# Adding both routed rows of a token to x on VectorE instead of summing them on GpSimd first

## The chip, the cores and the metric

The kernel runs on one core of one Trainium2 chip. The metric is the device time of one execution in microseconds (us): 355.01 as the median of three runs, which lie between 354.5 and 357.74. Engines are named as the profile does: PE is TensorE, DVE is VectorE, ACT is ScalarE, POOL is GpSimd, SP is SyncE (here it only issues DMAs).

## The reference

x has 1024 tokens of 256 numbers. It passes through two layers, each an attention and then a mixture of experts, always added to x with a gate:

```python
x = x + jnp.tanh(g_xattn[0]) * _L0_xattn_ref(_layernorm(x, axis=-1), ctx_2048)
x = x + jnp.tanh(g_ffn[0]) * _L0_ffn_ref(_layernorm(x, axis=-1), ...)
x = x + jnp.tanh(g_xattn[1]) * _L1_xattn_ref(_layernorm(x, axis=-1), ctx_2048, ctx_2048)
x = x + jnp.tanh(g_ffn[1]) * _L1_ffn_ref(_layernorm(x, axis=-1), ...)
```

The first "attention" is a product of values rounded to 8 bits; the second is a softmax attention of 8 heads. A mixture sends each token through one shared expert and through two of eight routed experts. Its result for a token is therefore the shared result plus two routed results, and x receives

```python
out = shared + first_routed + second_routed
x = x + tanh(g_ffn) * out
```

The routed results already carry the weight of their expert. The sum may be made in any order up to rounding: tanh(g) times the sum of both, added once, or tanh(g) times each, added one after the other.

## The kernel before, in words

The 1024 tokens lie in 8 tiles (NT) of 128 tokens; `x[:, i, :]` is tile i, 128 partitions by 256 numbers. Every engine has its own program, written out in its own order, and the programs meet at semaphores. An instruction that waits holds back all that stands behind it on its engine. `do(...)` in the DVE program marks an instruction on the semaphore `dve_step` and then waits for it (`settle`), so what follows runs only after the result is written.

A mixture runs in PE: first the tiles through the shared expert, then the routed tiles. For these POOL gathers token rows by index (L391) and scatters each routed result (L399) into a table `yd` in DRAM, so that the two results of one token lie side by side. In layer 0 the shared expert of the last two tiles comes after the routed ones (the "late" tiles, `add_late`, L1274). When all results are scattered, SP fetches the table back with four DMAs of 512 KB each (`load_pairs`, L310), two tiles in each; the semaphore `y_loaded[j]` tells that tiles 2j and 2j+1 are there. They land in `pairs`, where `pairs[:, i, 0, :]` and `pairs[:, i, 1, :]` are the first and the second routed result of tile i (in the rows `pairs` stands as `tmp`, whose memory it is).

Then POOL sums the two (`sum_pairs`, L426) and counts on `pairs_summed`, and DVE adds gate times sum to x (`receive`, L1366). There are two such places.

After layer 0: DVE's `prepare(i)` (L1378) is `receive` and then the statistics of the tile for the layer norm (`statistics`, L933). DVE prepares tiles 0 and 1, adds the second late tile, computes their scale (`rstd`), normalises them (L988) and thereby starts the attention on PE. Tiles 2 to 7 are then prepared among the first steps of the attention, in the order that L1417 to L1426 write out: `maximum(u)` (L1383) takes the largest scores of half a tile for ACT's exponentials (L595), `drain(u)` (L1390) copies transposed probabilities out of PSUM for PE. Then `rstd` and normalise follow for tiles 2 and 3, on which PE's scores (L869) for tile 2 wait (`q_normed`). POOL sums tiles 0 and 1, waits until tiles 0 and 1 are normalised (`q_normed`, L438), and sums the others; its next work is the attention's results (L442). PE meanwhile runs filler transposes (`stay_busy`, L630): four on each of the first two sums (L852), eight when the variance is there, then scores and transposes (L880).

At the end of layer 1: POOL sums tiles 0 to 6. DVE receives tiles 0 to 5; then it adds the first routed result of tile 7, receives tile 6, and adds the second routed result of tile 7 (`last_tile`, L1462). After each finished tile (`x_final`) SP issues a store of 128 KB (L324).

Of the kernel before, what the change touches and what calls it, by code (L numbers as in the profile page):

```python
# [27 lines left out]
NT = B * S // P  # L28
# [24 lines left out]
ALU = mybir.AluOpType  # L53
# [4 lines left out]
class Steps:  # L58
# [5 lines left out]
    def mark(self, ins):  # L64
        ins.then_inc(self.sem, 1)
        self.n += 1

    def settle(self):
        self.eng.wait_ge(self.sem, self.n)

    def do(self, ins):
        self.mark(ins)
        self.settle()
# [51 lines left out]
def build(nc, A):  # L125
    ctx = ExitStack()
    with ctx:
        def sb(name, shape, dt=F32):
            return ctx.enter_context(nc.sbuf_tensor(name, shape, dt))

        def sem(name):
            return ctx.enter_context(nc.semaphore(name))
# [5 lines left out]
        x = sb("x", [P, NT, D])  # L138
# [12 lines left out]
        first = [tmpA[:, i * D:(i + 1) * D] for i in range(2)]  # L151
# [3 lines left out]
        def carve(n):  # L155
# [14 lines left out]
        pairs = tmp[:, :].rearrange("p (i k d) -> p i k d", i=NT, k=TOPK)  # L170
# [3 lines left out]
                  for v in (xT[:, :, :].rearrange("p k t -> p (k t)"), quant[:, :].bitcast(F32))]  # L174
# [62 lines left out]
        q_normed, s_psum, negmax_ready, exp_done, pT_psum, pT_by_dve, pT_by_act = (  # L237
            sem(n) for n in ("q_normed", "s_psum", "negmax_ready", "exp_done", "pT_psum", "pT_by_dve", "pT_by_act"))
# [2 lines left out]
        var_ready, sqrt_ready, rstd_ready, xn_ready = (  # L241
            sem(n) for n in ("var_ready", "sqrt_ready", "rstd_ready", "xn_ready"))
        x_final, out_stored = sem("x_final"), sem("out_stored")
        pairs_summed = sem("pairs_summed")

        L = [Layer(0, A["h0"], sem, W0, xnd[0], yd[0], tg[:, 2:3], False, NT - 2, 0, 3,
                   (9, 16, 22, 27), (25, 28)),
             Layer(1, A["h1"], sem, W1, xnd[1], yd[1], tg[:, 3:4], True, NT, 1, 5,
                   (5, 11, 17, 23, 27, 28), (20, 25, 27, 29))]
# [80 lines left out]
        def _(pool):  # L330
            g = nc.gpsimd
# [70 lines left out]
            def dispatch(l):  # L402

                store_rows(l)
                split_gates(l)
                pool.wait_ge(l.slots_ready, 1)
                pool.wait_ge(l.rows_stored, 32)
                for t in range(l.early, l.early + AHEAD):
                    gather(l, t)

            def routed(l):

                last = last_of(pool, l)

                def where_rows(t):

                    return pool.If(last > t // 2 - 1) if t // 2 > l.fewest else nullcontext()

                for t in range(l.early, l.early + ROUTED):
                    if t + AHEAD < l.early + ROUTED:  # L420
                        with where_rows(t + AHEAD):
                            gather(l, t + AHEAD)
                    with where_rows(t):
                        scatter_back(l, t)

            def sum_pairs(l, first, last):  # L426

                for i in range(first, last):
                    pool.wait_ge(l.y_loaded[i // 2], 16)
                    g.tensor_tensor(pairs[:, i, 0, :], pairs[:, i, 0, :], pairs[:, i, 1, :], ALU.add  # L430
                                    ).then_inc(pairs_summed, 1)

            dispatch(L[0])
            routed(L[0])


            sum_pairs(L[0], 0, 2)
            pool.wait_ge(q_normed, 2)  # L438
            sum_pairs(L[0], 2, NT)
            for i in range(NT):  # L440
                pool.wait_ge(attn_ready, i + 1)
                g.tensor_tensor(x[:, i, :], x[:, i, :], attn[i % 2], ALU.add).then_inc(attn_added, 1)  # L442

            dispatch(L[1])
            routed(L[1])
            sum_pairs(L[1], 0, NT - 1)


        @block.scalar
# [177 lines left out]
        def _(pe):  # L627
            mm, tr = nc.tensor.matmul, nc.tensor.transpose

            def stay_busy(n):  # L630


                for _ in range(n):
                    tr(ps[0][:, 0:P], ident[:, :], ident[:, :])  # L634
# [214 lines left out]
            mixture(L[0])  # L849


            for i in range(2):  # L852
                pe.wait_ge(pairs_summed, i + 1)
                stay_busy(4)
            pe.wait_ge(var_ready, 3)
            stay_busy(8)

# [67 lines left out]
        def _(dve):  # L925
            v = nc.vector
            steps = Steps(dve, dve_step)
            do, mark, settle = steps.do, steps.mark, steps.settle
# [437 lines left out]
            def receive(l, i):  # L1366

                dve.wait_ge(l.shared_added, l.early)
                if i >= l.early:
                    dve.wait_ge(l.late_added, i - l.early + 1)  # L1370
                dve.wait_ge(pairs_summed, l.n * NT + i + 1)
                return v.scalar_tensor_tensor(x[:, i, :], pairs[:, i, 0, :], l.tg, x[:, i, :], ALU.mult, ALU.add)

            dve.wait_ge(tables_ready, 1)
            mixture(L[0])
# [2 lines left out]
            def prepare(i):  # L1378

                do(receive(L[0], i))  # L1380
                statistics(i)
# [77 lines left out]
            statistics(NT - 1)  # L1459

            mixture(L[1])
            def last_tile(k):  # L1462

                return v.scalar_tensor_tensor(x[:, NT - 1, :], pairs[:, NT - 1, k, :], L[1].tg, x[:, NT - 1, :],
                                              ALU.mult, ALU.add)

            for i in range(NT - 2):
                receive(L[1], i).then_inc(x_final, 1)
            dve.wait_ge(L[1].y_loaded[(NT - 1) // 2], 16)
            mark(last_tile(0))  # L1470
            receive(L[1], NT - 2).then_inc(x_final, 1)
            settle()
            last_tile(1).then_inc(x_final, 1)


# [49 lines left out]
```

## Time and profile before

| What | us |
|---|---|
| median of three runs | 355.01 |
| the profiled execution, its own time | 355.23 |
| its span, first to last instruction | 353.5 |
| PE busy | 270.8 |
| DVE busy | 194.2 |
| ACT busy | 121.1 |
| POOL busy | 105.0 |

A timeline row gives the start from the beginning of the span, the time of the instruction (or of a merged group, with xN), engine, line, operation, output<-inputs with their shapes and, in brackets, how long the engine sat idle just before and what ended that. Instructions of one engine overlap a little at their ends, so the next one can start before the first is over. "issue" is time in which an engine waited for nothing that the profile shows. In the rows of stretches the clock is the granted TensorE clock, where 1.00 is 2.4 GHz and 0.50 is 1.2 GHz.

### The profile page before, as it was taken

The numbers are of one execution on the slowest core, as the hardware profiler recorded it, in microseconds if no ns is written. First come the engines' busy times: TensorE is split into PE (matmuls) and PEld (weight loads), VectorE is DVE, ScalarE is ACT, GpSimd is POOL, SyncE is SP. The second block draws the span as 40 slices with busy tenths as digits, with TensorE's granted clock in tenths as the row PEclk, the third lists the DMA queues.
The fourth block names the chain that finished last, engine by engine and source line by source line (L and its number), as shares of the span: only waits on it lengthen the run. The fifth ranks groups of instructions, "written<-read, shape, count | busy, mean of one in ns | idle before, by whom it ended". The sixth has DMA issues, their size and how long they took to land.

```text
span 353.5 us, 5254 instructions
## 1 busy us (share of the span) xinstructions
PE 270.8 (77%) x1533; PEld 191.3 (54%) x1533; DVE 194.2 (55%) x504; ACT 121.1 (34%) x339; POOL 105.0 (30%) x142
## 2 busy tenths in 40 slices
PE   0106468989999999999748789986887799999600
PEld 0004345677777777777536466765654566666400
DVE  2899867942333333333389487775488244444433
ACT  2572463222112112211236287885421233322100
POOL 3000520152345444322250010101110636674442
PEclk9999999999999999999955699999999999999965
DMA  6999990011022122101600000000300212232172
GB/s 214 433 425 416 429 374 36 0 57 51 30 67 68 61 65 70 46 33 48 231 21 1 2 0 3 2 0 2 121 0 1 65 55 89 92 99 66 64 278 94
DMA packets 9697, 37.22 MB, mean 105 GB/s; under 512 B 2752, under 2 KB 3776, under 8 KB 8384
## 3 DMA queue, kind: packets, MB, share of 16 engines
q1 hardware_dynamic: 4464, 24.70, 17.5%
q0 software_dynamic: 4224, 12.06, 10.5%
q8 instruction: 19, 0.31, 0.4%
q10 hardware_dynamic: 976, 0.02, 0.2%
q14 instruction: 14, 0.11, 0.1%
HBM read 28.66 MB, written 8.13 MB: 104 GB/s over the span
## 4 chain that ended last, share of the span: by engine, by line
PE 44%; DVE 18%; issue 14%; POOL 9%; DMA 7%; ACT 4%; SPq 0%; POOLq 0%; DVEq 0%; ACTq 0%
PE score L730 15%; PE bank L749 9%; POOL yd L399 5%; PE score L869 5%; PE bank L880 4%; DMA tmp<-yd 3%; PE bank L892 3%; PE bank L738 2%; POOL rows L391 2%; DMA x<-in_x 2%; DVE quant L931 2%; DVE tmp L931 2%; PE bank L760 2%; DMA yd<-tmp,goes_to 1%; ACT tmp L595 1%
## 5 line engine op out<-in xcount | busy, mean ns | idle before, releaser
L730 PE MATMUL score<-W,tmp 128*128 x232 | 79.6, 479 | 0.0
L749 PE MATMUL bank<-W,tmp 128*128 (+1 forms) x260 | 64.6, 380 | 0.0
L399 POOL DMA_INDIRECT yd<-tmp,goes_to x38 | 37.5, 987 | 69.2 <-DVE tmp L1311 68.9
L1304 DVE COPY tmp<-bank 128x384 f32<-128x384 f32 (+1 forms) x38 | 18.8, 495 | 70.2 <-PE bank L738 70.1
L730 PEld LDWEIGHTS score<-W,tmp 128*128 128x128 f32 x232 | 41.2, 190 | 18.8 <-issue 6.9
L749 PEld LDWEIGHTS bank<-W,tmp 128*128 128x128 f32 x260 | 45.5, 191 | 4.3
L391 POOL DMA_INDIRECT rows<-xn,comes_from x38 | 36.7, 965 | 33.3 <-DVE comes_from L1271 22.3
L532 ACT ACTIVATE tmp<-score 128x341 f32<-128x341 f32 (+1 forms) x34 | 14.7, 433 | 61.5 <-PE score L730 61.5
L595 ACT ACTIVATE tmp<-score,negmax 128x256 f32<-128x256 f32 x64 | 29.6, 490 | 6.8 <-DVE negmax L1387 6.2
L525 ACT ACTIVATE tmp<-bank 128x256 f32<-128x256 f32 x38 | 14.6, 383 | 44.1 <-PE bank L760 44.1
L730 PE MATMUL score<-W,xT 128*128 128x341 f32 (+1 forms) x80 | 27.8, 486 | 0.0
L869 PE MATMUL score<-ctx_n,rows 32*128 32x256 f32 x128 | 20.8, 483 | 8.5 <-ACT tmp L595 5.2
L738 PEld LDWEIGHTS bank<-ident,tmp 128*128 128x128 f32 x130 | 17.0, 141 | 16.2 <-issue 9.3
L738 PE MATMUL bank<-ident,tmp 128*128 128x128 f32 x130 | 22.8, 274 | 0.0
L442 POOL TENSOR_TENSOR x<-x,rows 128x256 f32<-128x256 f32 x8 | 6.0, 753 | 53.7 <-DVE rows L1409 53.7
L931 DVE TENSOR_TENSOR tmp<-score,tmp 128x341 f32<-128x341 f32 (+1 forms) x34 | 16.3, 479 | 9.9 <-ACT tmp L532 9.8
L1387 DVE TENSOR_REDUCE negmax<-score 128x4 f32<-128x1024 f32 x16 | 19.5, 1217 | 2.8 <-PE score L869 2.7
L869 PEld LDWEIGHTS score<-ctx_n,rows 32*128 32x128 f32 x128 | 12.8, 226 | 13.1 <-issue 7.2
L880 PE MATMUL bank<-ident,tmp 128*128 128x128 f32 x128 | 19.2, 298 | 0.8 <-ACT xT L604 0.8
L730 PEld LDWEIGHTS score<-W,xT 128*128 128x128 f32 x80 | 14.9, 190 | 7.5 <-issue 3.3
L880 PEld LDWEIGHTS bank<-ident,tmp 128*128 128x128 f32 x128 | 15.1, 151 | 5.9 <-issue 4.4
L634 PE MATMUL score<-ident 128*128 128x128 f32 x66 | 12.7, 355 | 5.6 <-DVE small L931 3.2
(178 smaller groups left out, 367.0 us busy)
## 6 DMA issues: line engine op xcount, KB each, us to landing
W<-in_w SPq DMA_DIRECT2D x4, 2132.0 KB, 21.9
W<-in_w SPq DMA_DIRECT2D x4, 1408.0 KB, 38.4
tmp<-yd SPq DMA_DIRECT2D x8, 512.0 KB, 5.4
xn<-rows POOLq DMA_DIRECT2D x4, 512.0 KB, 3.5
W<-in_w SPq DMA_DIRECT2D x1, 1066.0 KB, 10.7
ctx_t<-in_ctx_t SPq DMA_DIRECT2D x2, 512.0 KB, 6.2
x<-in_x SPq DMA_DIRECT2D x2, 512.0 KB, 8.3
ctx_n<-in_ctx_n SPq DMA_DIRECT2D x1, 1024.0 KB, 30.6
```

The lines of the kernel that those rows point to most:

```text
L391: g.indirect_dma_start(out=xg[j % AHEAD], out_offset=None, in_=l.rows, in_offset=bass.IndirectOffsetOnAxis(ap=comes_from[:, j:j + 1], axis ...
L399: g.indirect_dma_start(out=l.yd, out_offset=bass.IndirectOffsetOnAxis(ap=goes_to[:, j:j + 1], axis=0), in_=yrow[j % RING], in_offset=None) ...
L532: s.activation(sU[t % 2][:, 0:l.hidden], ps[2 * (t % 2)][:, 0:l.hidden], ACT.Silu, scale=scale).then_inc(l.silu_done, 1)
L595: last = s.activation(probs[u % 2][:, n, :], ps[u % 2 * 2 + n // 2][:, n % 2 * S:(n % 2 + 1) * S], ACT.Exp, bias=negmax[u % 2][:, n:n + 1] ...
L730: last = mm(ps[bank][:, 0:n], tokens, cols(w, k * l.per_kb + at, n), start=(k == 0), stop=(k == KB - 1))
L738: last = tr(ps[5][:, c * P:(c + 1) * P], hbuf[t % 2][:, c * P:(c + 1) * P], ident[:, :])
L749: last = mm(bank, hT[t % 2][:, c, :], cols(w, l.down + c * D, D), start=(c == 0), stop=(c == C - 1))
L869: last = mm(ps[h][:, t * S:(t + 1) * S], xn[r, i, t * P:(t + 1) * P], keys[r, i * S:(i + 1) * S], start=True, stop=True)
L880: last = tr(ps[4 + n][:, k * S + t * P:k * S + (t + 1) * P], probs[u % 2][:, 2 * n + t, k * P:(k + 1) * P], ident[:, :])
L931: return v.tensor_tensor(out, a, b, op)
L1304: v.tensor_copy(hT[t % 2][:, 0:l.chunks, :].rearrange("p c t -> p (c t)"), ps[5][:, 0:l.chunks * P]).then_inc(l.hT_by_dve, 1)
L1387: v.tensor_reduce(negmax[u % 2][:, :], score[:, u % 2 * 2:u % 2 * 2 + 2, :].rearrange("p h (t s) -> p (h t) s", t=2), AX.X, ALU.max, negat ...
```

## The change

POOL's `sum_pairs` and its semaphore go, with POOL's wait for `q_normed`. `receive` waits for the fetched pairs themselves and adds to x first the one routed result and then, after that add has been written, the other, each with the gate. It does so for all tiles of both layers, so `last_tile` goes and layer 1 ends with `receive` for tiles 0 to 7 in order. PE's fillers after layer 0 hang on the first two fetches, eight on each.

```diff
-            def sum_pairs(l, first, last):
-
-                for i in range(first, last):
-                    pool.wait_ge(l.y_loaded[i // 2], 16)
-                    g.tensor_tensor(pairs[:, i, 0, :], pairs[:, i, 0, :], pairs[:, i, 1, :], ALU.add
-                                    ).then_inc(pairs_summed, 1)
-
             dispatch(L[0])
             routed(L[0])
 
 
-            sum_pairs(L[0], 0, 2)
-            pool.wait_ge(q_normed, 2)
-            sum_pairs(L[0], 2, NT)
             for i in range(NT):
                 pool.wait_ge(attn_ready, i + 1)
                 g.tensor_tensor(x[:, i, :], x[:, i, :], attn[i % 2], ALU.add).then_inc(attn_added, 1)
 
             dispatch(L[1])
             routed(L[1])
-            sum_pairs(L[1], 0, NT - 1)
...
-            for i in range(2):
-                pe.wait_ge(pairs_summed, i + 1)
-                stay_busy(4)
+            for j in range(2):
+                pe.wait_ge(L[0].y_loaded[j], 16)
+                stay_busy(8)
             pe.wait_ge(var_ready, 3)
             stay_busy(8)
...
                 dve.wait_ge(l.shared_added, l.early)
                 if i >= l.early:
                     dve.wait_ge(l.late_added, i - l.early + 1)
-                dve.wait_ge(pairs_summed, l.n * NT + i + 1)
-                return v.scalar_tensor_tensor(x[:, i, :], pairs[:, i, 0, :], l.tg, x[:, i, :], ALU.mult, ALU.add)
+                dve.wait_ge(l.y_loaded[i // 2], 16)
+                do(v.scalar_tensor_tensor(x[:, i, :], pairs[:, i, 0, :], l.tg, x[:, i, :], ALU.mult, ALU.add))
+                return v.scalar_tensor_tensor(x[:, i, :], pairs[:, i, 1, :], l.tg, x[:, i, :], ALU.mult, ALU.add)
...
             mixture(L[1])
-            def last_tile(k):
-
-                return v.scalar_tensor_tensor(x[:, NT - 1, :], pairs[:, NT - 1, k, :], L[1].tg, x[:, NT - 1, :],
-                                              ALU.mult, ALU.add)
-
-            for i in range(NT - 2):
+            for i in range(NT):
                 receive(L[1], i).then_inc(x_final, 1)
-            dve.wait_ge(L[1].y_loaded[(NT - 1) // 2], 16)
-            mark(last_tile(0))
-            receive(L[1], NT - 2).then_inc(x_final, 1)
-            settle()
-            last_tile(1).then_inc(x_final, 1)
```

DVE after layer 0, in the kernel before, from the normalising of tiles 0 and 1 (L988) over tile 2 to the first maximum. L1372 is the add of the sum, BN_STATS the statistics; in brackets stand the semaphores that an instruction waits for.

```order
L981 TENSOR_SCALAR small<-small 128x2 [waits dve_step]
L988 TENSOR_SCALAR rows<-x,small 128x256 [waits rstd_ready]
L988 TENSOR_SCALAR rows<-x,small 128x256
L1372 SCALAR_TENSOR_TENSOR x<-tmp,tg,x 128x256 [waits pairs_summed,shared_added_0]
L935 BN_STATS st<-x 128x6 [waits dve_step]
L1387 TENSOR_REDUCE negmax<-score 128x4 [waits s_psum]
```

The same place in the changed kernel; its line numbers are 11 or 12 smaller, and L1360 and L1361 are the two adds.

```order
L969 TENSOR_SCALAR small<-small 128x2 [waits dve_step]
L976 TENSOR_SCALAR rows<-x,small 128x256 [waits rstd_ready]
L976 TENSOR_SCALAR rows<-x,small 128x256
L1360 SCALAR_TENSOR_TENSOR x<-tmp,tg,x 128x256 [waits y_loaded1_0,shared_added_0]
L1361 SCALAR_TENSOR_TENSOR x<-tmp,tg,x 128x256 [waits dve_step]
L923 BN_STATS st<-x 128x6 [waits dve_step]
L1376 TENSOR_REDUCE negmax<-score 128x4 [waits s_psum]
```

The wait for POOL's sum became a wait for the fetch, and between the add and the statistics stands a second add, which waits for the first. The same has happened at the seven other tiles; the order of the maxima, copies and tiles is kept.

DVE at the end of layer 1, in the kernel before: six tiles, then tile 7 in two parts around tile 6.

```order
L1372 SCALAR_TENSOR_TENSOR x<-tmp,tg,x 128x256 [waits pairs_summed,shared_added_1,dve_step]
L1372 SCALAR_TENSOR_TENSOR x<-tmp,tg,x 128x256 [waits pairs_summed,shared_added_1] x5
L1464 SCALAR_TENSOR_TENSOR x<-tmp,tg,x 128x256 [waits y_loaded3_1]
L1372 SCALAR_TENSOR_TENSOR x<-tmp,tg,x 128x256 [waits pairs_summed,shared_added_1]
L1464 SCALAR_TENSOR_TENSOR x<-tmp,tg,x 128x256 [waits dve_step]
```

The same place in the changed kernel, the first two tiles and the first of each later fetch.

```order
L1360 SCALAR_TENSOR_TENSOR x<-tmp,tg,x 128x256 [waits y_loaded0_1,shared_added_1,dve_step]
L1361 SCALAR_TENSOR_TENSOR x<-tmp,tg,x 128x256 [waits dve_step]
L1360 SCALAR_TENSOR_TENSOR x<-tmp,tg,x 128x256 [waits y_loaded0_1,shared_added_1]
...
L1360 SCALAR_TENSOR_TENSOR x<-tmp,tg,x 128x256 [waits y_loaded1_1,shared_added_1]
...
L1360 SCALAR_TENSOR_TENSOR x<-tmp,tg,x 128x256 [waits y_loaded2_1,shared_added_1]
...
L1360 SCALAR_TENSOR_TENSOR x<-tmp,tg,x 128x256 [waits y_loaded3_1,shared_added_1]
```

Nine adds became sixteen, in pairs whose second waits for the first, and the tiles leave in their order.

## Rows read from the trace of the kernel before

**Rows 1.** DVE timeline, 174 to 177: start, us, engine, line, operation, shape, count, idle before.
```profile
174.80 0.87 DVE L1372 SCALAR_TENSOR_TENSOR x<-tmp,tg,x 128x256 f32<-128x256 f32 x1 [2.37 <-POOL tmp L430]
...
176.05 0.47 DVE L1372 SCALAR_TENSOR_TENSOR x<-tmp,tg,x 128x256 f32<-128x256 f32 x1
176.56 0.43 DVE L935 BATCH_NORM_STATS2 st<-x 128x6 f32<-128x256 f32 x1
```

**Rows 2.** POOL timeline, 173 to 185: the sums of pairs after layer 0.
```profile
173.99 1.41 POOL L430 TENSOR_TENSOR tmp<-tmp 128x256 f32<-128x256 f32 x2 [5.62 <-DMA tmp<-yd]
180.26 4.49 POOL L430 TENSOR_TENSOR tmp<-tmp 128x256 f32<-128x256 f32 x6 [4.87 <-DVE rows L988]
```

**Rows 3.** DVE timeline, 181 to 197: tiles 2 to 7 among the maxima.
```profile
181.10 0.85 DVE L1372 SCALAR_TENSOR_TENSOR x<-tmp,tg,x 128x256 f32<-128x256 f32 x1 [0.92 <-POOL tmp L430]
...
182.32 1.21 DVE L1387 TENSOR_REDUCE negmax<-score 128x4 f32<-128x1024 f32 x1
183.45 0.73 DVE L1372 SCALAR_TENSOR_TENSOR x<-tmp,tg,x 128x256 f32<-128x256 f32 x1
...
188.24 1.21 DVE L1387 TENSOR_REDUCE negmax<-score 128x4 f32<-128x1024 f32 x1
189.65 0.69 DVE L1394 COPY xT<-bank 128x512 f32<-128x512 f32 x1 [0.20 <-PE bank L880]
...
192.07 1.23 DVE L1387 TENSOR_REDUCE negmax<-score 128x4 f32<-128x1024 f32 x1 [0.15 <-issue]
...
196.28 0.73 DVE L988 TENSOR_SCALAR rows<-x,small 128x256 f32<-128x256 f32 x2
```

**Rows 4.** Stretches: us, busy (count) of five engines, granted clock, DMA share, GB/s.
```profile
178.00:179.00 1.00, 0.83 (x4) 0.83 (x5) 0.59 (x4) 0.83 (x2) 0.00 (x0) 0.50 0.00 0
180.20:196.30 16.10, 9.86 (x48) 6.71 (x48) 14.19 (x39) 8.92 (x34) 4.49 (x6) 0.50 0.00 1
201.00:201.50 0.50, 0.50 (x13) 0.14 (x5) 0.00 (x0) 0.00 (x0) 0.00 (x0) 0.62 0.00 0
343.00:344.00 1.00, 0.00 (x0) 0.00 (x0) 1.00 (x2) 0.00 (x0) 0.80 (x1) 0.50 0.98 391
```

**Rows 5.** PE timeline, 178 to 206.
```profile
178.17 1.97 PE L634 MATMUL score<-ident 128*128 128x128 f32 x8 [2.07 <-DVE small L931]
180.07 2.10 PE L869 MATMUL score<-ctx_n,rows 32*128 32x256 f32 x16
...
191.55 1.97 PE L880 MATMUL bank<-ident,tmp 128*128 128x128 f32 x8
196.75 2.08 PE L869 MATMUL score<-ctx_n,rows 32*128 32x256 f32 x8 [3.23 <-DVE rows L988]
...
203.54 1.09 PE L880 MATMUL bank<-ident,tmp 128*128 128x128 f32 x8
204.99 1.13 PE L869 MATMUL score<-ctx_n,rows 32*128 32x256 f32 x8 [0.35 <-ACT tmp L595]
```

**Rows 6.** Timeline of the tail, POOL and DVE.
```profile
340.67 3.13 POOL L430 TENSOR_TENSOR tmp<-tmp 128x256 f32<-128x256 f32 x4 [5.45 <-DMA tmp<-yd]
341.53 2.95 DVE L1372 SCALAR_TENSOR_TENSOR x<-tmp,tg,x 128x256 f32<-128x256 f32 x4 [7.96 <-POOL tmp L430]
...
344.14 2.47 POOL L430 TENSOR_TENSOR tmp<-tmp 128x256 f32<-128x256 f32 x3 [0.34 <-DMA tmp<-yd]
...
346.81 0.47 DVE L1464 SCALAR_TENSOR_TENSOR x<-tmp,tg,x 128x256 f32<-128x256 f32 x1
...
347.60 0.47 DVE L1464 SCALAR_TENSOR_TENSOR x<-tmp,tg,x 128x256 f32<-128x256 f32 x1
```

**Rows 7.** Chain of waits: start, us, what; the part through the first maxima.
```profile
182.32 1.22 DVE negmax L1387
183.57 1.94 ACT tmp L595 x8
...
185.64 2.08 PE score L869 x8
187.72 1.91 PE bank L880 x8
189.71 1.94 ACT tmp L595 x8
191.67 0.16 DVE small L957
```

More of the change, by code:

```diff
@@ L243, in build @@
         x_final, out_stored = sem("x_final"), sem("out_stored")
-        pairs_summed = sem("pairs_summed")
         L = [Layer(0, A["h0"], sem, W0, xnd[0], yd[0], tg[:, 2:3], False, NT - 2, 0, 3,
```

## The prediction

> **What bounds the kernel now.** The change touches two stretches: the one after layer 0, where each token receives its two routed rows and the second layer's attention begins, and the end of layer 1. I read the DVE timeline of the first stretch, then POOL's and PE's beside it, then the tail, then the chain of waits.
>
> After layer 0 the fetched pairs land, POOL sums the pair of a tile, DVE adds the sum to x (L1372) and takes the tile's statistics (L935). DVE starts tile 0 at 174.80, 0.81 us after POOL began at 173.99 [rows 1, 2]. Tiles 2 to 7 are woven between the score maxima (L1387). DVE waits 0.92 us for POOL's third sum before 181.10; from there until it writes the normalised tiles at 196.28 it is idle for 0.20 us before 189.65 and 0.15 us before 192.07 [rows 3]. Of the 16.10 us to 196.30 it is counted busy for 14.19 [rows 4]; what is left, beside the three waits (1.27 with the one at 181.10), are short gaps around dependent small instructions, 0.6 in all. PE, the engine with the most work over the program, does not set this stretch. It ends a block at 193.52 and waits 3.23 us until 196.75, when DVE has normalised tile 2 [rows 5]. So a microsecond more on DVE between 174 and 196 should reach the end of the kernel as a microsecond.
>
> In the tail POOL starts when the first of four fetches lands, at 340.67, and stops for the third until 344.14; DVE starts at 341.53 and its last add ends at 348.07 [rows 6].
>
> **Price of one add.** On an idle POOL an add of a 128x256 tile on DVE takes 0.47 us; beside a POOL sum the same instruction takes 0.73 to 0.87 [rows 1, 3]. The changed kernel makes two adds per tile, and the second waits for the first as the statistics now wait for the add: from the add at 176.05 to its statistics at 176.56 is 0.51 us [rows 1]. Independent adds start 0.40 apart (two steps from 346.81 to 347.60) [rows 6].
>
> **Layer 0, on DVE.**
> - Added: eight second adds, 8 x 0.51 = +4.08 us. Nothing hides them, since this is the engine that the next stage waits for.
> - Removed: the waits for POOL's first sum, 0.81, and its third, 0.92. The fetched pairs themselves are there: DMA is at 0.00 from 178.00 [rows 4], before tile 2 is due.
> - Removed: slowed adds beside POOL. 0.87, 0.85 and 0.73 become 0.47: 0.40 + 0.38 + 0.26 = 1.04 [rows 1, 3].
> - Removed: the 0.20 wait for PE before 189.65. The first maximum comes 0.98 sooner (tile 0 and 1 gain 0.81 + 0.40 - 1.02 = 0.19, tile 2 gains 0.92 + 0.38 - 0.51 = 0.79), and ScalarE and PE follow it, while DVE reaches that copy later. The 0.15 names no releaser, and I leave it.
> - Sum: 4.08 - 0.81 - 0.92 - 1.04 - 0.20 = **+1.11 us**. On the way the first maximum begins at 181.34 instead of 182.32, the third at 189.06 instead of 188.24, the normalising near 197.4 instead of 196.28, and PE's scores for tile 2 near 197.85 instead of 196.75.
>
> Bound above: the first maximum also waits for PE's first eight score matmuls, merged with the next eight in the row from 180.07 to 182.17 [rows 5]. If their signal came only with the sixteenth (182.17 - 0.19), the maximum would begin near 182.0 and the sum be +1.7. I take +1.11, as eight of sixteen should end about half way. Below, the first rival is the bound.
>
> **Layer 0, on the others.** POOL loses eight sums and then waits for the attention either way, so their removal is worth the DVE waits and no more. PE's eight filler matmuls on two sums become sixteen on two fetches, for which it no longer waits POOL's time. Behind them it idles 2.07 us before 178.17, and eight fillers at half rate take 1.97 [rows 5]: the eight more fit. Were the pause gone they would cost those 1.97 at most.
>
> **TensorE's clock.** The granted clock is 0.50 (1.2 GHz) from 180.20 to 196.30 and on average 0.62 between 201.00 and 201.50, on its way to 1.00 (2.4 GHz), after PE had worked from 196.75 on [rows 4, 5]. If it rose at the same moment although PE starts 1.1 us later, 1.1 us less of work would run at half rate: -0.55. If it rose only behind the next transposes, scores and transposes, these would cost 0.88 + 0.95 + 0.88 = 2.7 more (1.97 against 1.09, 2.08 against 1.13) [rows 5]. PE comes out of a pause as before, so I take 0, nearer to the first, and keep both ends. Between 178 and 196 the clock matters little, as DVE sets the pace.
>
> **Tail, layer 1.** Seven POOL sums go and sixteen adds stand in a row from 340.67. Seven tiles at 0.51 + 0.40 and an eighth at 0.51 + 0.47 end at 340.67 + 7.35 = 348.02; now it is 348.07. Tile 4 would begin at 344.31, just after the third fetch (344.14); tile 6 at 346.13, while POOL's last of three unbroken sums, which reads the fourth fetch, began about 0.9 before 346.61 [rows 6]. The stores begin some 0.7 us sooner and share a full DMA (0.98, 391 GB/s) [rows 4] with the last two fetches; one 128 KB store more ahead of them is 0.3 us. So -0.05, with the ends -0.05 and +0.3.
>
> **A rule weighed.** A POOL sum takes some 0.7 us (1.41 for two, 4.49 for six), a DVE add 0.47 [rows 1, 2]. The Trainium skill, GPSIMD Engine Reference, section Engine selection, puts elementwise work on VectorE, since GpSimd is about twice as slow for two inputs. The trace agrees in direction, with 1.5 for the ratio. By that rule the change should win, about as the second rival has it. But POOL's sums lie beside DVE's work, and two of eight are waited for: the sum goes by the waits.
>
> **Rivals.**
> 1. *DVE does not set the stretch, and the sooner first maximum arrives whole.* For it: the chain of waits runs from 183.57 to 191.67 through ScalarE's exponentials and PE before it returns to DVE [rows 7]. Then all comes 0.98 sooner, and 0.05 in the tail: 355.23 - 1.03 = 354.2, faster. It decides if DVE has over 2 us of slack between 182 and 196; against it, DVE idles 0.35 there [rows 3]. Chance 0.12.
> 2. *Each handover lies on the path.* Then eight times 0.73 - 0.51 and the slowed adds are gained: 355.23 - 1.76 - 1.04 = 352.4. Against it: of the adds in [rows 1, 3] only those at 174.80 and 181.10 wait for POOL. Chance 0.04. It is the skill's rule, GPSIMD Engine Reference of the Trainium skill, taken to its end.
> 3. *PE stays at 1.2 GHz longer behind the later start*, +1.3 (half of the bound) to +2.7 on the forecast: 357.6 to 359.0. For it: one execution shows one moment of the rise. Chance 0.17.
> 4. *The clock returns at the same moment*: 356.3 - 0.55 = 355.7, in effect no change. Chance 0.17.
>
> **The numbers.** The forecast has the remaining 0.50. The profiled execution took 355.23 (span 353.5 and 1.7 around it), 0.22 above the median of 355.01; the timed runs span 354.5 to 357.74. 355.23 + 1.11 - 0.05 = **356.3**. The range reaches down to the first rival (354.2) and up into the third (358.3), over the +1.7 bound. About 1% (3.55 us) is what a measurement of this kernel can tell from no change. Faster than 351.5 takes the second rival with a favourable clock: 0.04. Slower than 358.6 takes the far end of the third, or its middle with the +1.7: 0.10. Within: 0.86.
>
> **What the changed profile would show.** Two adds per tile on DVE, each 0.47, the second 0.51 after the first; no POOL sum; the first maximum about 7.35 us after the first fetch is there (181.34 against 173.99), 1.0 sooner than now, the third 15.1 after, 0.8 later than now; no DVE idle of note until the normalising 23.4 after it; PE's wait before the scores of tile 2 near 5.2 instead of 3.23, as it stops 0.9 sooner and starts 1.1 later; the last add ending 7.4 us after the first fetch of layer 1. The forecast is wrong if the normalising comes sooner than 22.5 after the fetch, if adds take longer than 0.47 with POOL idle, if the last fetches slip by more than 0.3, or if the difference comes from another stage.

## The result, and the profile after

The changed kernel takes 353.65 us (median of 14 runs, 352.8 to 356.24); the kernel before, run beside it, takes 356.17 (14 runs, 354.5 to 358.76). The ratio is 0.9928, with a 95% interval from 0.9905 to 0.9951: the change makes the kernel 0.7% faster, about 2.5 us. The forecast was 356.3 with a range from 354.2 to 358.3, that is, 1.1 us slower. It was wrong in sign, and the time lies below the range.

The execution that was profiled took 355.29 us, second slowest of the 14, with a span of 353.5; TensorE was granted half its rate from 39.0 to 45.8 and from 49.2 to 52.6, before the places of the change are reached, where the profiled execution of the kernel before had the full one. So the two spans are equal, and each stretch is measured here from its own start.

These are the rows of the DVE timeline of the changed kernel that answer to [rows 1, 3]; the columns are those of [rows 1].

```profile
174.86 0.48 DVE L1360 SCALAR_TENSOR_TENSOR x<-tmp,tg,x 128x256 f32<-128x256 f32 x1 [1.80 <-DMA tmp<-yd]
175.38 0.48 DVE L1361 SCALAR_TENSOR_TENSOR x<-tmp,tg,x 128x256 f32<-128x256 f32 x1
175.90 0.43 DVE L923 BATCH_NORM_STATS2 st<-x 128x6 f32<-128x256 f32 x1
...
180.81 0.48 DVE L1360 SCALAR_TENSOR_TENSOR x<-tmp,tg,x 128x256 f32<-128x256 f32 x1
...
182.71 1.23 DVE L1376 TENSOR_REDUCE negmax<-score 128x4 f32<-128x1024 f32 x1 [0.43 <-PE score L857]
...
190.46 1.21 DVE L1376 TENSOR_REDUCE negmax<-score 128x4 f32<-128x1024 f32 x1
...
198.47 0.74 DVE L976 TENSOR_SCALAR rows<-x,small 128x256 f32<-128x256 f32 x2
```

DVE starts as soon as the first fetch is there, at 174.86. The add of tile 2 at 180.81 has lost its 0.92 us wait for POOL. The first maximum begins 182.71 - 174.86 = 7.85 us after the fetch. In the kernel before it began 182.32 - 173.99 = 8.33 after it, if POOL's start marks the fetch [rows 2, 3]. The normalising begins 198.47 - 174.86 = 23.61 us after the fetch, where it began 196.28 - 173.99 = 22.29 after it [rows 2, 3]. So layer 0 lost 1.32 us, as the forecast said in kind.

PE waits longer for it. Its timeline in the same stretch answers to [rows 5]:

```profile
180.78 1.89 PE L857 MATMUL score<-ctx_n,rows 32*128 32x256 f32 x16
...
198.94 2.08 PE L857 MATMUL score<-ctx_n,rows 32*128 32x256 f32 x8 [5.01 <-DVE rows L976]
```

The wait before the scores of tile 2 is 5.01 us, where it was 3.23 [rows 5].

The end of layer 1, DVE's timeline again, answers to [rows 6]:

```profile
343.81 0.48 DVE L1360 SCALAR_TENSOR_TENSOR x<-tmp,tg,x 128x256 f32<-128x256 f32 x1 [7.84 <-DMA tmp<-yd]
...
350.94 0.48 DVE L1361 SCALAR_TENSOR_TENSOR x<-tmp,tg,x 128x256 f32<-128x256 f32 x1
```

The last add starts at 350.94 and is over 0.48 later, at 351.42: 7.61 us after the first fetch. The kernel before needed 348.07 - 340.67 = 7.40 [rows 6]. This stage lost 0.2 us too. Neither of the two places in which the change works became shorter, and yet the kernel is faster.

What is left is the stretch behind the last add. The span ends 353.5 - 351.42 = 2.1 us after it; before, it ended 353.5 - 348.07 = 5.4 us after it. The view of the waits of SP shows what stood there. Its columns are the line that waits, what it waits for, the total in us, how many times and the longest. First the kernel before, from 345 to the end:

```profile
SPq L127 <- PEq L127: 3.4, 1, 3.4
SPq L324 <- DVE x L1372: 2.1, 3, 1.1
SPq L127 <- DMA out<-x: 1.4, 1, 1.4
```

Then the same view of the changed kernel:

```profile
SPq L323 <- DVE x L1361: 7.3, 8, 3.1
SPq L127 <- DMA out<-x: 1.4, 1, 1.4
SPq L127 <- PEq L127: 0.2, 1, 0.2
```

L127 stands for the program's own frame, not for a line of the work. After the wait for the last store (1.4 in both) the kernel before waits 3.4 us more, the changed one 0.2. The releaser is named as PE's queue, but PE was long done. The single records of POOL and SP, which no grouped row shows because a drain is not counted as busy time, tell who it was. Start, duration, engine, operation:

```
before
345.71 0.900 GpSimd TENSOR_TENSOR    last sum (L430), ends 346.61
345.36 7.876 GpSimd DRAIN            (L127), ends 353.24
350.06 0.007 Sync   DRAIN            SP is through, the last store has landed
353.28       GpSimd EVENT_SEMAPHORE  the end
after
336.66 0.967 GpSimd DMA_INDIRECT     last scatter (L398), ends 337.63
337.24 6.997 GpSimd DRAIN            (L127), ends 344.24
353.31 0.007 Sync   DRAIN            SP is through
353.34       GpSimd EVENT_SEMAPHORE  the end
```

POOL closes its program with a drain, which ends 353.24 - 346.61 = 6.63 us after its last instruction before, and 344.24 - 337.63 = 6.61 after it now. The end of the program needs both POOL and SP. Before, SP was through at 350.06 and the program waited for POOL until 353.28. Now POOL is through nine microseconds before SP.

### The profile page after: what moved, and what is told of

It is laid out like the page before. It is cut to its first block, busy times and chain, and to the rows that moved or that the text cites. A ratio compares the mean times of both kernels' runs of the same rounds, so it can differ in the third digit from the quotient of the medians.

```text
span 353.5 us, 5270 instructions
## 1 busy us (share of the span) xinstructions
PE 273.1 (77%) x1541; PEld 193.1 (55%) x1541; DVE 198.2 (56%) x519; ACT 121.5 (34%) x339; POOL 93.8 (27%) x127
## 4 chain that ended last, share of the span: by engine, by line
PE 45%; DVE 20%; issue 15%; POOL 9%; DMA 7%; ACT 2%; POOLq 0%; SPq 0%; DVEq 0%; ACTq 0%
PE score L718 15%; PE bank L737 9%; POOL yd L398 5%; PE score L857 5%; PE bank L868 4%; DMA tmp<-yd 3%; PE bank L880 3%; PE bank L726 2%; POOL rows L390 2%; DMA x<-in_x 2%; DVE quant L919 2%; DVE tmp L919 2%; DVE x L1360 2%; PE score L678 2%; DMA yd<-tmp,goes_to 2%
## 5 line engine op out<-in xcount | busy, mean ns | idle before, releaser
L390 POOL DMA_INDIRECT rows<-xn,comes_from x38 | 36.7, 965 | 33.3 <-DVE comes_from L1259 22.3
L726 PE MATMUL bank<-ident,tmp 128*128 128x128 f32 x130 | 22.8, 273 | 0.0
L868 PE MATMUL bank<-ident,tmp 128*128 128x128 f32 x128 | 20.1, 307 | 0.8 <-ACT xT L592 0.8
L635 PE MATMUL score<-ident,tmp 128*128 128x128 f32 x16 | 3.9, 423 | 17.0 <-DVE tmp L919 17.0
```

What stands on the lines that cost most here:

```text
L390: g.indirect_dma_start(out=xg[j % AHEAD], out_offset=None, in_=l.rows, in_offset=bass.IndirectOffsetOnAxis(ap=comes_from[:, j:j + 1], axis ...
L726: last = tr(ps[5][:, c * P:(c + 1) * P], hbuf[t % 2][:, c * P:(c + 1) * P], ident[:, :])
L868: last = tr(ps[4 + n][:, k * S + t * P:k * S + (t + 1) * P], probs[u % 2][:, 2 * n + t, k * P:(k + 1) * P], ident[:, :])
```

## The experiments

Three theories stood at the start. **A**: the gain is the end of the program, POOL's closing behind its last sum, and layer 0 loses about a microsecond. **B**: the gain is in TensorE's clock or in the fillers. **C**: layer 0 gains from the adds on DVE, in a way that the profiled execution does not show. All runs are ratios to the kernel before on the same chip, in five rounds. Every kernel computes the whole result.

**1. The end of layer 1 alone.** Layer 0 stays as it was; DVE makes sixteen adds at the end, and POOL sums nothing there.

```diff
-            sum_pairs(L[1], 0, NT - 1)
...
+                dve.wait_ge(L[1].y_loaded[i // 2], 16)
+                do(v.scalar_tensor_tensor(x[:, i, :], pairs[:, i, 0, :], L[1].tg, x[:, i, :], ALU.mult, ALU.add))
+                return v.scalar_tensor_tensor(x[:, i, :], pairs[:, i, 1, :], L[1].tg, x[:, i, :], ALU.mult, ALU.add)
...
+            for i in range(NT):
+                receive_both(i).then_inc(x_final, 1)
```

> The kernel before, with the change made at the end of layer 1 alone: DVE makes the sixteen adds there, POOL sums pairs only after layer 0. Theory A (the end of the program waits for POOL: its closing instruction lasts some 6.6 us after its last sum, past the last store, and the change takes that sum away): about 3.2 us faster than before, ratio 0.991, faster than the whole change. Theory B (the clock: more fillers on PE, or another moment of the start of the attention, keep TensorE at 2.4 GHz in more executions): no change, 1.000, as nothing before the tail is touched. Theory C (the adds of layer 0 on DVE save more than the trace of one execution showed): no change, 1.000.

Measured: 353.14 us, ratio 0.9922 [0.9886, 0.9958]. The end alone gives as much as the whole change. POOL's last scatter ends at 335.14 and its drain at 341.75 (6.61 later); SP is through at 350.62 and the program ends at once.

**2. Layer 0 alone.** The changed kernel with the old end of layer 1.

```diff
-            sum_pairs(L[0], 0, 2)
-            pool.wait_ge(q_normed, 2)
-            sum_pairs(L[0], 2, NT)
...
+            for j in range(2):
+                pe.wait_ge(L[0].y_loaded[j], 16)
+                stay_busy(8)
```

(and `receive` of layer 0 with two adds, as in the change)

> The changed kernel, with the end of layer 1 put back as it was before: POOL sums there, DVE adds both results and PE has its sixteen fillers after layer 0. Theory A: about 1.2 us slower than before, ratio 1.003, as the added work on DVE of layer 0 is all that is left. Theory B and C: about 2.5 us faster, 0.993, as the whole change.

Measured: 356.89 us, ratio 1.0026 [1.0004, 1.0048]. Layer 0 loses 0.9 us, and C falls: it would have needed 0.993. So does B as the cause of the whole gain, since the fillers are in this kernel too. The product of the first two ratios is 0.9948, within the interval of the whole change.

**3. The whole change, and one tiny instruction of POOL at the end.** It sets one unused number in each partition when the last tile of x is final, and no engine waits for it.

```diff
             routed(L[1])
+            pool.wait_ge(x_final, NT)
+            g.memset(ints[:, 63:64], 0)
```

> The changed kernel with one tiny instruction on POOL (a memset of one number in each partition) behind its last scatter, which waits until DVE has finished the last tile. No data depends on it. Theory A: POOL's closing instruction can only begin there and lasts 6.6 us, so the end moves from 0.35 us behind the last store's landing to 6.9 us behind the last add: about 5.0 us slower than the changed kernel, some 2.5 slower than before, ratio 1.007. If the closing time depends on what POOL has computed, less. Theories B and C: as the changed kernel, 0.993.

Measured: 358.4 us, ratio 1.0052 [1.0023, 1.008]; against the changed kernel's 0.9928 that is 1.24%, or 4.4 us, for an instruction of 0.099 us. The waits of SP from 345 on:

```profile
SPq L127 <- PEq L127: 5.1, 1, 5.1
...
SPq L127 <- DMA out<-x: 1.4, 1, 1.4
```

POOL's memset ends at 350.28 and its drain at 356.89, 6.61 later; SP was through at 352.01. The program waits 5.1 us, where the changed kernel waited 0.2. This shows theory A by itself: with the same work on all other engines, the end moves with POOL's last instruction.

**4. The fillers alone.** The kernel before, with PE's fillers on the fetches.

```diff
-            for i in range(2):
-                pe.wait_ge(pairs_summed, i + 1)
-                stay_busy(4)
+            for j in range(2):
+                pe.wait_ge(L[0].y_loaded[j], 16)
+                stay_busy(8)
```

> The kernel before with the changed fillers alone: eight transposes on each of the first two fetches after layer 0 instead of four on each of the first two sums. Theory A: no change, between 0.998 and 1.002. Theory B: if the fillers hold the clock, some 2.5 us faster, 0.993. Theory C: no change.

Measured: 355.94 us, ratio 0.9974 [0.9949, 0.9999]. The interval only just leaves out 1, and the value lies far from the 0.993 of theory B. In the trace nothing is gained up to the scores of tile 2: their rows are normalised 22.3 us after the fetch, as before. At most the fillers are worth some tenths of a per cent.

**5. The end, with the adds of two tiles interleaved.** In experiment 1 each second add waits for the first of the same tile to be written. Here the adds of the two tiles of a fetch alternate (first of A, first of B, second of A, second of B).

```diff
-            sum_pairs(L[1], 0, NT - 1)
...
+                mark(add_one(2 * j, 0))
+                first_of = steps.n
+                mark(add_one(2 * j + 1, 0))
+                dve.wait_ge(steps.sem, first_of)
+                add_one(2 * j, 1).then_inc(x_final, 1)
+                settle()
+                add_one(2 * j + 1, 1).then_inc(x_final, 1)
```

> As the first experiment (only the end of layer 1 changed), with the adds of the two tiles of a fetch interleaved: first result of both tiles, then second result of both, so that no add stands right behind the one that it waits for. If DVE's row of adds sets the end now, as theory A says: independent adds start 0.40 us apart instead of 0.51 and 0.40 in turn, the last two tiles end 1.8 us behind the fourth fetch, about 6.6 us behind the first instead of 7.4; some 0.7 us faster than the first experiment, ratio 0.990. If the stores or the fetches set it: as the first experiment, 0.992.

Measured: 352.71 us, ratio 0.9915 [0.9888, 0.9941]. DVE's timeline at the end has all sixteen adds in one row:

```profile
342.09 6.42 DVE L1463 SCALAR_TENSOR_TENSOR x<-tmp,tg,x 128x256 f32<-128x256 f32 x16 [8.20 <-DMA tmp<-yd]
```

They take 6.42 us instead of 7.95 in experiment 1, where DVE also waits 0.44 for the third fetch (7.61 in the changed kernel). The difference to experiment 1 is 0.07%, and its interval is wider than that; the timeline shows the gain, the time does not settle it.

**6. Half on POOL.** At the end of layer 1 POOL sums tiles 0 to 3, and DVE makes both adds for tiles 4 to 7 only.

```diff
-            sum_pairs(L[1], 0, NT - 1)
+            sum_pairs(L[1], 0, NT // 2)
...
+            for i in range(NT // 2, NT):
+                dve.wait_ge(L[1].y_loaded[i // 2], 16)
+                do(add_one(i, 0))
+                add_one(i, 1).then_inc(x_final, 1)
```

> As the first experiment, but POOL still sums tiles 0 to 3 of layer 1, and DVE makes both adds for tiles 4 to 7 alone. Theory A, with a closing time of 6.6 us behind POOL's last instruction whatever it is: the sums end 3.15 us behind the first fetch, the closing 9.8 behind it, and the last store lands about as late: ratio 0.992 to 0.994, as the first experiment. If any sum on POOL at the end costs the whole 3.3 us: 1.000.

Measured: 354.4 us, ratio 0.9937 [0.9914, 0.996]. POOL's last sum ends at 346.29 and its drain at 352.92, SP is through at 352.52. The closing is still the last, by 0.4 us: in this execution the second fetch landed 3.9 us after the first (POOL's sums of it start at 344.89, those of the first at 341.00), so the last of four sums ended 5.29 us after the first fetch, hardly sooner than the last of the seven before (346.61 - 340.67 = 5.94). What counts is when POOL's last instruction ends, not how many it has.

**7. Both ends improved, first attempt.** The end of experiment 5; in layer 0 DVE makes both adds of tiles 0 and 1 (interleaved), and POOL sums tiles 2 to 7 as soon as they are fetched, without the old wait for `q_normed`. PE's fillers hang on the fetches as in the change; that part and the adds themselves are left out here.

```diff
-            sum_pairs(L[0], 0, 2)
-            pool.wait_ge(q_normed, 2)
             sum_pairs(L[0], 2, NT)
...
-                prepare(i)
+                dve.wait_ge(steps.sem, first_two + 2 + i)
+                statistics(i)
```

> The end of layer 1 as in the experiment with interleaved adds; after layer 0 DVE adds both results of tiles 0 and 1 (interleaved) as soon as the first fetch is there, POOL sums tiles 2 to 7 at once from the second fetch on, before DVE needs them; fillers as in the change. If DVE's time between the fetch and the normalising of tile 2 is what counts, the waits of 0.81 and 0.92 us and some 0.6 us of slowed adds go for 0.4 us of further adds: about 2 us less than the interleaved tail alone, ratio 0.984 to 0.986. If the waits after layer 0 are hidden: 0.990.

Measured: 353.61 us, ratio 0.9913 [0.9876, 0.9949]: no better than the end alone, a miss of 0.5%. The timeline of POOL and that of DVE show why:

```profile
176.19 4.45 POOL L430 TENSOR_TENSOR tmp<-tmp 128x256 f32<-128x256 f32 x6 [7.10 <-DMA tmp<-yd]
```

```profile
174.97 1.67 DVE L1417 SCALAR_TENSOR_TENSOR x<-tmp,tg,x 128x256 f32<-128x256 f32 x4 [1.84 <-DMA tmp<-yd]
...
177.60 1.01 DVE L928 TENSOR_TENSOR small<-st 128x2 f32<-128x2 f32 x3
178.65 0.65 DVE L953 TENSOR_SCALAR small<-small 128x2 f32<-128x2 f32 x1
179.21 0.15 DVE L954 SCALAR_TENSOR_TENSOR small<-small 128x2 f32<-128x2 f32 x1
179.28 0.70 DVE L955 TENSOR_SCALAR small<-small 128x2 f32<-128x2 f32 x1
180.01 0.64 DVE L928 TENSOR_TENSOR small<-small 128x2 f32<-128x2 f32 x1
...
181.38 0.16 DVE L928 TENSOR_TENSOR small<-small 128x2 f32<-128x2 f32 x1
...
181.98 0.74 DVE L985 TENSOR_SCALAR rows<-x,small 128x256 f32<-128x256 f32 x2
```

POOL's six sums run from 176.19 to 180.63. In this time four instructions in the chain of tiny ones that computes the scale of tiles 0 and 1 take 0.64 to 0.70 us each, where one of them takes 0.16 at 181.38, after POOL is done. The last four sums, 0.715 us each, end at 178.59, 179.27, 179.95 and 180.63 by their single records, and the slow instructions of DVE end at 178.61, 179.30, 179.98 and 180.65: each ends with the POOL sum at hand. The normalising of tiles 0 and 1 begins 7.0 us after the fetch (181.98 - 174.97); the old wait for `q_normed` had kept POOL out of just this chain.

**8. Fewer fillers.** The changed kernel with four fillers on each fetch instead of eight.

```diff
-                stay_busy(8)
+                stay_busy(4)
```

> The changed kernel with four fillers instead of eight on each of the first two fetches. If the fillers do nothing: as the changed kernel, 0.993. If the 0.26% that the fillers alone gave are theirs: 0.995 to 0.997.

Measured: 355.45 us, ratio 0.9961 [0.9935, 0.9988]. That is 0.33% above the changed kernel, and agrees with the gain of experiment 4 in size. But the interval overlaps with that of the changed kernel, 0.9905 to 0.9951. Both experiments point the same way; neither settles it.

**9. Both ends improved, second attempt.** As experiment 7, but DVE makes both adds of tile 2 as well, and POOL sums tiles 3 to 7 only once the first scores are there, beside DVE's first maximum. The fillers and the end of layer 1 are those of experiment 7 and are left out here.

```diff
-            sum_pairs(L[0], 0, 2)
-            pool.wait_ge(q_normed, 2)
-            sum_pairs(L[0], 2, NT)
+            pool.wait_ge(s_psum, 1)
+            sum_pairs(L[0], 3, NT)
...
+            dve.wait_ge(L[0].y_loaded[1], 16)
+            for k in range(TOPK):
+                do(v.scalar_tensor_tensor(x[:, 2, :], pairs[:, 2, k, :], L[0].tg, x[:, 2, :], ALU.mult, ALU.add))
+            statistics(2)
```

> The end of layer 1 with interleaved adds on DVE; after layer 0 DVE adds both results of tiles 0 and 1 (interleaved) and of tile 2, POOL sums tiles 3 to 7 and starts only when PE's first scores are done, beside DVE's first maximum; fillers as in the change. If the sums of the experiment before failed because they ran beside DVE's chain of small two-input instructions, which then took 0.64 to 1.01 us instead of 0.16 to 0.29, this chain is short again: the time from the first fetch to the normalising of tile 2 is 21 to 21.5 us instead of 22.3 (before), 23.3 (that experiment) and 23.6 (the changed kernel), and the ratio 0.987 to 0.990. If DVE's time there does not count: 0.991, as the interleaved tail alone.

Measured: 350.54 us, ratio 0.9844 [0.9815, 0.9873]: faster than both kernels, 1.6% below the one before, and below the 0.987 to 0.990 that was expected. DVE's timeline:

```profile
174.25 1.67 DVE L1418 SCALAR_TENSOR_TENSOR x<-tmp,tg,x 128x256 f32<-128x256 f32 x4 [2.12 <-DMA tmp<-yd]
...
176.89 0.29 DVE L929 TENSOR_TENSOR small<-st 128x2 f32<-128x2 f32 x3
177.22 0.17 DVE L954 TENSOR_SCALAR small<-small 128x2 f32<-128x2 f32 x1
...
181.15 1.23 DVE L1385 TENSOR_REDUCE negmax<-score 128x4 f32<-128x1024 f32 x1
...
194.87 0.73 DVE L986 TENSOR_SCALAR rows<-x,small 128x256 f32<-128x256 f32 x2
```

POOL's timeline beside it:

```profile
181.20 3.81 POOL L430 TENSOR_TENSOR tmp<-tmp 128x256 f32<-128x256 f32 x5 [12.98 <-PE score L867]
```

The small chain is fast again (0.29 for three, where experiment 7 had 1.01). The normalising begins 194.87 - 174.25 = 20.62 us after the fetch, 1.67 sooner than in the kernel before and 2.99 sooner than in the changed one. Against experiment 5, which has the same end, the ratio falls by 0.7%, 2.5 us; the trace shows 1.67 of them up to the normalising. The fillers differ too, and the rest I did not trace.

**10. Long fillers.** The changed kernel with 24 fillers instead of 8 on the second fetch, so that PE does not pause before the first scores.

```diff
-                stay_busy(8)
+                stay_busy(24 if j else 8)
```

> The changed kernel with 24 instead of eight fillers on the second fetch, so that PE works without a break from the first fetch to the scores. If a longer stretch at 2.4 GHz behind the fetches is worth something: faster than the changed kernel, 0.989 to 0.991, and the clock falls later than at 179. If, as the prediction has it, DVE sets the pace there and the clock between 178 and 196 does not matter: 0.993, with the clock low again by the scores of tile 2.

Measured: 353.72 us, ratio 0.9937 [0.9909, 0.9965], the same as the changed kernel. PE's and DVE's timelines:

```profile
174.05 5.17 PE L622 MATMUL score<-ident 128*128 128x128 f32 x40 [0.28 <-DMA tmp<-yd]
...
197.64 2.08 PE L857 MATMUL score<-ctx_n,rows 32*128 32x256 f32 x8 [5.01 <-DVE rows L976]
```

```profile
181.43 1.21 DVE L1376 TENSOR_REDUCE negmax<-score 128x4 f32<-128x1024 f32 x1
```

The granted clock stayed full until 184.5; in the profile of the changed kernel it fell at 178.9, was back from 182.3 to 185.7, and fell again. The first maximum began 181.43 - 174.10 = 7.33 us after the fetch with no wait for PE, where the changed kernel needed 7.85. But experiment 3, with the changed kernel's eight fillers, shows the same 7.33 (below), so the long fillers are not shown to be the cause. By 197.64 the clock was low again and PE waited the same 5.01 us. The half a microsecond is below what the time can show.

## Why the prediction was wrong, step by step

**Price of one add: right.** Each add takes 0.47 to 0.49 us, and the second starts 0.52 after the first (174.86 and 175.38); the prediction had 0.47 and 0.51.

**Layer 0: right in kind, 1.32 us for 1.11.** The forecast had the first maximum 7.35 us after the fetch; it came at 7.85. The idle time of 0.43 in its row is the bound above that the prediction named: it waits for PE's first scores. PE spent 1.89 us on these sixteen matmuls from 180.78, and the clock was at half from 178.9 to 182.3. In experiment 3, whose layer 0 is that of the changed kernel, the clock was full until 184.2, and they took 1.16. PE's and DVE's timelines there:

```profile
179.90 1.16 PE L859 MATMUL score<-ctx_n,rows 32*128 32x256 f32 x16 [0.65 <-DVE rows L978]
```

```profile
181.46 1.21 DVE L1378 TENSOR_REDUCE negmax<-score 128x4 f32<-128x1024 f32 x1
```

DVE does not wait, and the first maximum begins 181.46 - 174.13 = 7.33 us after the fetch, the third 15.06 and the normalising 23.07; experiment 10 has the same three to 0.01. The forecast was 7.35, 15.1 and 23.4. So "between 178 and 196 the clock matters little" was wrong by half a microsecond: with the clock full at the first scores layer 0 loses 0.78 us, with the clock at half 1.32. The last 0.3 are the two short waits of [rows 3]. From start to start the 0.20 was worth 0.29 (the copy begins 1.12 after the third maximum instead of 1.41), and the 0.15, which I had left standing, was worth 0.24 (the fourth maximum begins 0.08 after the instruction ahead of it instead of 0.32). Experiment 2 gives the price in the kernel's time: +0.26% [0.04, 0.48], 0.9 us.

**Rival 1 (DVE does not set the stretch) and rival 2 (each handover lies on the path): both wrong**, though both said faster. Rival 1 and rival 2 put the gain into layer 0. That the 354.2 of rival 1 lies within 0.6 us of the measured time is luck. Rival 2 took the rule of the Trainium skill, GPSIMD Engine Reference, section Engine selection, to its end: elementwise work belongs on VectorE because GpSimd is slower at it. Here the rule's outcome came true and its reason did not. By experiment 2, moving the sums of layer 0 to DVE costs 0.26%, and the best kernel of this study, experiment 9, leaves five of eight sums on POOL.

**TensorE's clock: rival 3 appears in the profile, but not because of the change.** The granted clock rose at 206.2 in the changed kernel, 7.3 us after PE began the scores of tile 2 (198.94); before, it rose at 201.4, 4.6 after them (196.75, [rows 5]). From these scores to the fillers at the end of the attention PE needed 247.61 - 198.94 = 48.67 us, where it had needed 244.54 - 196.75 = 47.79. So this execution paid 0.88 us, less than the 1.3 to 2.7 of the rival. But the same stretch in the other profiles reads:

```
layer 0 as before:  before 47.79, experiment 1 47.86, 4 48.68, 5 48.68, 6 47.47
layer 0 changed:    after 48.67, experiment 2 48.03, 3 48.67, 7 48.69, 8 48.66, 9 48.01, 10 47.45
```

(4 has the new fillers, 7 and 9 have a layer 0 of their own.) Both groups reach from about 47.5 to 48.7, and the stretch goes with the moment of the rise: 47.45 to 47.86 where the clock rose 3.9 to 4.9 us after the start of these scores, 48.66 to 48.69 where it rose 6.5 to 7.3 after it. That moment differs from execution to execution with the old layer 0 too; the upper value stands in two of five with the old one and in four of seven with a changed one. A forecast of 0 was reasonable here; whether the change moves the chance of the later rise is left open by twelve executions.

**Fillers: taken at 0, perhaps worth 0.3%.** Experiments 4 and 8 point to a gain of 0.26% and 0.33%, about a microsecond, which lies in the direction of a faster changed kernel. Whether it is there stays open.

**Tail: the step that failed.** The prediction has -0.05 for it, and the sum "355.23 + 1.11 - 0.05". The adds themselves were sized well, 7.61 us from fetch to last add for 7.4 expected. But the sum carried the old end along, the 5.4 us from the last add to the end of the span, as if it were a constant. It fell to 2.1, which is -3.3 us. "POOL loses eight sums ... so their removal is worth the DVE waits and no more" was said of layer 0, where it held; for the tail the prediction assumed the same and compared the last adds alone. POOL's last sum ended at 346.61 [rows 6], before the last add, and I took that as proof that POOL was done. It was done with its sums, not with its program. Of the signs of being wrong that the prediction named, the one that mattered is "the difference comes from another stage": it comes from the stretch behind the last add, for which the sum has no term.

The view of SP's waits had shown it beforehand, in a row of 3.4 us at the program's frame behind the last store's landing. It needed one question: who ends this wait? The name in the row, PE's queue, was misleading, but PE had nothing to do at that time. With that row the sum would have been 355.23 + 1.11 + 0.2 - 3.3 = 353.2, that is 2.0 us faster, for the 2.5 measured beside the kernel before. That 353.2 also lies close to the 353.65 is in part luck, since the kernel before took 356.17 in those runs and not 355.23.

**The sum in the two traces.** From the first fetch of layer 0 to the end the kernel before took 353.48 - 173.99 = 179.49 us, the changed one 353.54 - 174.86 = 178.68. The difference, -0.81, is +1.32 to the scores of tile 2 (24.08 for 22.76), +0.88 in the attention (the clock), +0.06 from there to the first fetch of layer 1, +0.21 in the adds and -3.28 behind the last one. Up to the first fetch the changed kernel was 0.87 later in this execution, where the change has not yet begun, and so both spans are 353.5. Without the 0.88 of the clock the trace gives -1.69 us, for -2.5 in the medians, whose interval is 0.8 us to either side.

## What to carry to other kernels

Read the very end of the profile like any other stage: list which engine finishes last, with its closing, and what the program waits for behind the last store. An engine that gets its last instruction late can set the end of the kernel even if nobody needs its result any more, so an engine with a long closing should be the first to finish. Where work must stay on GpSimd beside VectorE, put it beside an instruction that the trace shows undisturbed, such as the large maximum here, not beside a chain of small dependent ones.

## What the runs showed of the hardware

**The closing of POOL.** The drain at the end of POOL's program ended 6.61 to 6.63 us after its last instruction in all twelve profiles. It was the same behind a sum of 0.9 us (6.63 before), a scatter (6.61 in the changed kernel) and a memset of 0.099 us (6.61 in experiment 3). What it does in this time no run shows. No other engine has such a closing here: in the same profiles DVE's drain ended 0.05 us after its last add, and the drains of SP, PE and ACT took 0.007 to 0.008.

**DVE beside POOL.** The end times of experiment 7 (178.61 beside 178.59, 179.30 beside 179.27, 179.98 beside 179.95, 180.65 beside 180.63) show that even an instruction on 128x2 numbers can be held until a POOL sum is over. The Trainium skill, SBUF — State Buffer, section Who interferes with whom, says that VectorE and GpSimd share a pair of ports under an exclusive lock, and that VectorE contends for it with two inputs in SBUF or in its two-port modes. The trace agrees, with 0.64 to 0.70 us in place of 0.16. It also shows the large maximum of experiment 9 undisturbed, whose input is the scores: it takes 1.23 us with POOL's sums beside it, as it does without them in the changed kernel.

**The clock from run to run.** Among the 14 runs of the changed kernel the mean granted clock lay between 0.931 and 0.952, and the times between 356.24 and 352.8, the lowest clock at the longest time and the highest at the shortest. A difference of a microsecond in this kernel is read from one execution only stage by stage.
